# A fused attention and expert block on eight cores: the scores for the maxima by halves of 64 rows, and a new order of calls

## The chip, the cores and the metric

One Trainium2 chip, all eight cores, each with two of the sixteen batches; no core talks to another. The time is device microseconds of the slowest core.

## The reference

x is [16, 512, 256], the context [16, 64, 256] (heads H = 16 of 16 numbers), the feed-forward width F = 1024, with E = 8 low-rank experts of rank 4. All is float32.

```
s   = (q * scale) k^T + (1 - mask) * -10000        # per head, 512 x 64, q from layernorm(x)
x   = x + tanh(g0) * softmax(s) v
n   = layernorm(x);  e = argmax(softmax(n gate^T + gate_b))
h_e = relu(n wi^T + wi_b + (n A_e^T) B_e^T)        # only the expert that won counts
x   = x + tanh(g1) * (h_e wo^T + wo_b)
```

## The kernel before, in words

A core's 1024 rows of x are four units (u, a, f = 0 to 3) of T = 256 rows, two to a batch; a unit is two tiles (t) of 128 rows, the 256 numbers of a row are two halves (k, g) of 128. Matmul operands are float32 in the format fp32r, split into a high and a low part (xh and xl, qh and ql, hh and hl, wi[0] and wi[1]), so that most products are made of three matmuls. There are eight PSUM banks of 512 columns: fb[0..3], sc[0], sc[1], mx, my.

For each unit: layer norm (statistics_x on VectorE, rstd_x on GpSimd, normalize_x on ScalarE), transposes (turn_x, L589), queries (L602), split into qh and ql. Then the softmax needs, for each row and pair of heads, a maximum ahead of the exact scores. `scores_for_max` (L617 to L661) makes approximate scores with rows of x in the output's partitions: qh against km, in which each head's keys stand in its own 16 rows (zero elsewhere). Output i of four is tile t, half g, 512 columns (8 heads x 64 keys) in one bank; `maxima` (DVE, L993) reduces each output to 8 negated maxima, and nm is transposed (turn_max, L663). The mask is added to these scores in two ways:

- units 0 and 1 (`products`, `mask_for_max`, L642 to L649): one matmul of 128 rows and 512 columns for the product and one for the mask (bT, high part in rows 0 to 63, low part in 64 to 127, against `both`, a scaled identity);
- units 2 and 3: for each half of the heads (side) a matmul of 256 columns whose stationary operand qm has the queries in the 64 rows of these heads and the mask in the other 64; km has a one-hot mask in its other rows. SyncE copies mask and queries into qm by DMA (place_mask, L261; place_queries, L268; qm_in and mask_in tell that they landed), ScalarE writes the one-hot rows into km (mask_one_hot, L408).

The exact scores (bias L677, scores L691, subtract_maxima L703) have the keys in the partitions and use 32-row tiles of TensorE: for each g, three sets of four matmuls (r = 0 to 3), each with 32 rows and 256 columns and its own bank, and at the end four more for the maxima. ScalarE takes the exponential of the four banks (probabilities, L495); `values` (L721) multiplies with v in 32-column tiles, one bank i in 64 or two in 128 matmuls of 34 columns; attended_halves and residual (DVE) give x1. The feed-forward part follows: turn_x1 (L737), gate (L747, 32-column tiles) and routing on DVE, turn_lowrank, then per bank `hidden` (hidden_base L767 and hidden_lowrank: 14 matmuls of 256 columns), `hiddens` on ScalarE (relu, hh) and on DVE (hl), and `output` (L803) of 8 x 3 matmuls of 256 columns for each t, written in quarters of 6.

Each engine runs one program, in an order written out by hand at the end of its block: SyncE's DMA issues, GpSimd from L382, ScalarE from L513, TensorE from L813, VectorE from L1084. PE interleaves the attention of unit u+2 and the feed-forward of unit u. A call waits on semaphores of the others (for instance `smax_done.wait(pe, u, i - 2)`), and whatever stands behind it on its engine waits with it. keep_warm (L570) is a matmul whose result nobody reads.

Of the kernel before, what the change touches and what calls it, by code (L numbers as in the profile page):

```python
# [14 lines left out]
F32 = mybir.dt.float32  # L15
# [4 lines left out]
P = 128  # L20
# [4 lines left out]
SK = 64  # L25
# [44 lines left out]
def build(nc, x, kbundle, maskT, wqT, wvT, bv, wiT, woT, lowT, wo_b, y):  # L70
    with ExitStack() as ctx:
# [29 lines left out]
        bT = sb("bT", [P, U * T], F32R)  # L101

# [27 lines left out]
        qm = sb("qm", [P, U - PARTS, SIDES, KT, T], F32R)  # L130
# [38 lines left out]
        mask_in, qm_in = sem("mask_in"), Events(sem("qm_in"), SIDES * DMA, first=PARTS)  # L169
# [7 lines left out]
        bT_hi, bT_done, km_one = sem("bT_hi"), sem("bT_done"), sem("km_one")  # L177
# [38 lines left out]
        def smax_ps(u, i):  # L216
            return (fb[i] if u == 1 or u == 0 and i >= KT else sc[i % KT])[:, :]
# [19 lines left out]
        def mask_rows(side):  # L237
            return side_rows(1 - side)

# [6 lines left out]
        def _(sp):  # L246
# [3 lines left out]
            def copy(dst, src):  # L250
                return sp.dma_start(dst.bitcast(F32), src.bitcast(F32))

# [7 lines left out]

            def place_mask():  # L261
                sp.wait_ge(bT_hi, 2)
                for side in range(SIDES):
                    for u in range(PARTS, U):
                        src = bT[0:SK, cols(u)].unsqueeze(1).to_broadcast([SK, KT, T])
                        copy(qm[mask_rows(side), u - PARTS, side, :, :], src).then_inc(mask_in, DMA)

            def place_queries(u):  # L268
                qh_done.wait(sp, u)
                for side in range(SIDES):  # L270
                    copy(qm[side_rows(side), u - PARTS, side, :, :], qh[side_rows(side), :, :]).then_inc(qm_in.sem, DMA)
# [27 lines left out]
        def _(pool):  # L299
# [79 lines left out]

# [14 lines left out]
            output_bias(0)  # L394
            rstd_x(3)
            output_bias(1)
            for a in range(2, U):
                rstd_x1(a)
                output_bias(a)

        @block.scalar
        def _(act):
# [4 lines left out]

            def mask_one_hot():  # L408
# [160 lines left out]
        def _(pe):  # L569
# [47 lines left out]
            def scores_for_max(u, *tiles):  # L617
                for i in tiles:
# [3 lines left out]
                    elif u > 1:  # L622
                        smax_done.wait(pe, u, i - 2)
# [579 lines left out]
```

## Time and profile before

| | us |
|---|---|
| median of 3 runs (lowest, highest) | 114.05 (107.79, 114.52) |
| the profiled execution, its own time | 106.37 |
| its span, first to last instruction, slowest core | 104.7 |
| spans of the eight cores | 103.3 to 104.7 |
| busy: PE matmuls, PE weight loads, DVE, ACT, POOL | 97.6, 86.1, 62.9, 48.2, 37.2 |

Busy times are inside the span. PE's matmuls are pipelined: a row's duration has the latency in it, and the distance from one start to the next is what a matmul costs in a full stretch.

### The profile page before, as it was taken

Reading aid. Unit: us, or ns where it says so; the run is one execution under the profiler, and the core shown is the slowest. Engines: PE = TensorE matmul, PEld = TensorE weight load, DVE = VectorE, ACT = ScalarE, POOL = GpSimd, SP = SyncE. Lnnn points to the kernel's source line nnn. Section 1 sums busy time; section 2 is a strip of 40 time slices with the busy share of each in tenths; the row PEclk is TensorE's granted clock in tenths of the full one; section 3 lists DMA queues with packets and bytes.
Section 4 is the critical chain, followed back from the end, with each engine's and each line's share of the span. In section 5 each row is a group of like instructions: output and inputs, shape, how many; then the busy total and the mean of one; then the engine's idle time right before and its main releaser. Section 6 shows DMA issues by size and latency. Waiting matters only on the chain.

```text
span 104.7 us, 3244 instructions; the slowest of 8 cores (103.3 to 104.7 us)
## 1 busy us (share of the span) xinstructions
PE 97.6 (93%) x1361; PEld 86.1 (82%) x1361; DVE 62.9 (60%) x185; ACT 48.2 (46%) x91; POOL 37.2 (36%) x70
## 2 busy tenths in 40 slices
PE   4976998999899999999999999999999999999990
PEld 3746664788289899897999998979999999999980
DVE  5653899939935989878042698573128808425301
ACT  4323517698779755915543426404522370144000
POOL 6121669729999088937000004500000450000000
PEclk9999999999999999999999999999999999999999
DMA  1999999500610310001000320010100001100011
GB/s 38 256 235 323 319 272 320 119 0 9 166 34 3 82 31 0 3 0 56 0 0 6 81 76 0 0 50 9 50 6 0 0 0 53 53 0 0 6 50 50
DMA packets 3921, 7.22 MB, mean 69 GB/s; under 512 B 479, under 2 KB 2144, under 8 KB 3778
## 3 DMA queue, kind: packets, MB, share of 16 engines
q1 hardware_dynamic: 3906, 7.01, 23.9%
q8 instruction: 11, 0.18, 0.7%
q14 instruction: 4, 0.03, 0.1%
HBM read 4.91 MB, written 1.05 MB: 57 GB/s over the span
## 4 chain that ended last, share of the span: by engine, by line
PE 72%; DVE 12%; DMA 7%; ACT 4%; issue 2%; SPq 1%; ACTq 0%; DVEq 0%
PE fb L782 8%; PE fb L812 8%; PE fb L783 7%; PE fb L787 7%; PE fb L813 7%; PE fb L814 7%; DMA kb_raw<-kbundle 7%; DVE nm L1000 5%; PE sc L717 4%; PE fb L794 4%; PE fb L699 3%; PE my L744 2%; PE fb L674 2%; PE my L753 2%; PE sc L633 2%
## 5 line engine op out<-in xcount | busy, mean ns | idle before, releaser
L812 PE MATMUL fb<-wo,hh 128*128 128x256 f32 x64 | 19.1, 298 | 0.0
L813 PE MATMUL fb<-wo,hh 128*128 128x256 f32 x64 | 18.0, 282 | 0.0
L814 PE MATMUL fb<-wo,hl 128*128 128x256 f32 x64 | 18.0, 281 | 0.0
L1075 DVE SCALAR_TENSOR_TENSOR hl<-fb,hh 128x512 fp32r<-128x512 f32 x16 | 11.0, 685 | 11.4 <-ACT hh L511 11.4
L511 ACT ACTIVATE hh<-fb 128x512 fp32r<-128x512 f32 x16 | 9.6, 597 | 17.4 <-PE fb L794 17.4
L782 PE MATMUL fb<-x1h,wi 128*128 128x256 f32 x64 | 17.3, 292 | 0.0
L783 PE MATMUL fb<-x1h,wi 128*128 128x256 f32 x64 | 16.5, 280 | 0.0
L787 PE MATMUL fb<-x1l,wi 128*128 128x256 f32 x64 | 12.7, 279 | 0.0
L812 PEld LDWEIGHTS fb<-wo,hh 128*128 128x128 f32 x64 | 12.1, 189 | 0.4
L782 PEld LDWEIGHTS fb<-x1h,wi 128*128 128x128 f32 x64 | 12.1, 189 | 0.2
L813 PEld LDWEIGHTS fb<-wo,hh 128*128 128x128 f32 x64 | 12.2, 190 | 0.0
L814 PEld LDWEIGHTS fb<-wo,hl 128*128 128x128 f32 x64 | 12.2, 190 | 0.0
L783 PEld LDWEIGHTS fb<-x1h,wi 128*128 128x128 f32 x64 | 12.1, 189 | 0.0
L346 POOL TENSOR_TENSOR ve<-mv,eps 128x2 f32<-128x2 f32 x4 | 0.8, 195 | 29.0 <-DVE mv L1029 28.9
L787 PEld LDWEIGHTS fb<-x1l,wi 128*128 128x128 f32 x64 | 9.8, 188 | 0.0
L794 PE MATMUL fb<-ucT,loraB 98*128 98x256 f32 x32 | 9.0, 286 | 0.0
L495 ACT ACTIVATE pT<-fb 128x512 f32<-128x512 f32 x12 | 6.3, 600 | 4.7 <-PE sc L709 4.1
L1081 DVE SCALAR_TENSOR_TENSOR x<-fb,kb_raw,x 128x256 f32<-128x256 f32 x8 | 3.8, 480 | 6.9 <-PE fb L814 6.9
L1000 DVE TENSOR_REDUCE nm<-sc 128x8 f32<-128x512 f32 x10 | 6.7, 684 | 0.7 <-PE sc L633 0.7
L359 POOL TENSOR_TENSOR x<-x,wob_b 128x256 f32<-128x256 f32 x8 | 5.7, 735 | 2.5 <-ACT x1n L464 2.5
L572 PE MATMUL fb<-hh 128*128 128x512 f32 x13 | 5.1, 563 | 1.5 <-DVE hh L1084 1.5
L717 PE MATMUL sc<-vv,pT 128*32 128x34 f32 x512 | 6.2, 199 | 0.0
(160 smaller groups left out, 224.1 us busy)
## 6 DMA issues: line engine op xcount, KB each, us to landing
xt<-x SPq DMA_DIRECT2D x4, 256.0 KB, 8.8
wi_raw<-wiT SPq DMA_DIRECT2D x2, 512.0 KB, 8.9
wo_raw<-woT SPq DMA_DIRECT2D x1, 1024.0 KB, 12.8
y<-x SPq DMA_DIRECT2D x8, 128.0 KB, 1.7
qm<-bT SPq DMA_DIRECT2D x4, 128.0 KB, 2.4
qm<-qh SPq DMA_DIRECT2D x4, 128.0 KB, 2.7
kb_raw<-kbundle SPq DMA_DIRECT2D x1, 431.0 KB, 7.1
lb_raw<-lowT SPq DMA_DIRECT2D x1, 392.0 KB
```

Of the source, the lines that this page charges most:

```text
L495: act.activation(pT[:, a % 2, i:NP:PT, :], pairs_of(scores_ps(a, i)), ACT.Exp, scale=SCALE).then_inc(pT_done.sem, 1)
L511: act.activation(hh[:, 2 * i:2 * i + 2, :], pairs_of(fb[i]), ACT.Relu).then_inc(hh_done.sem, 1)
L717: last = pe.matmul(sc[t][part, j * 2 * VW:(j + 1) * 2 * VW], pT[:, a % 2, j, t * P + q * PR:t * P + (q + 1) * PR], v, start=True, stop=True)
L782: pe.matmul(out, wi[:, 0, k, c], x1h[:, f % 2, k, :], start=k == 0, stop=False)
L783: pe.matmul(out, wi[:, 1, k, c], x1h[:, f % 2, k, :], start=False, stop=False)
L787: pe.matmul(out, wi[:, 0, k, c], x1l[:, f % 2, k, :], start=False, stop=False)
L794: last = pe.matmul(hidden_ps(i), loraB[0:LK, i * P:(i + 1) * P], ucT[0:LK, f % 2, :], start=False, stop=True)
L812: pe.matmul(o, hh[:, i, c], wo[:, i, 0, :], start=i == 0, stop=False)
L813: pe.matmul(o, hh[:, i, c], wo[:, i, 1, :], start=False, stop=False)
L814: last = pe.matmul(o, hl[:, i, c], wo[:, i, 0, :], start=False, stop=i == FT - 1)
L1000: dve.tensor_reduce(nm[:, u % 2, t, :, 2 * g:2 * g + 2], smax_ps(u, i).rearrange("p (r h k) -> p r h k", r=PT, h=2), AX_X, ALU.max, negate ...
L1075: dve.scalar_tensor_tensor(hl[:, 2 * i:2 * i + 2, :], pairs_of(fb[i]), 0.0, hh[:, 2 * i:2 * i + 2, :].bitcast(F32), ALU.max, ALU.subtract) ...
```

## The change

- All four units compute the scores for the maxima alike. Output i = 2t + side: the heads of one half of rows (side), both g beside each other in one bank. `masks_for_max(u, t)` opens both banks with the mask: for units 0 and 1 with 128 rows as before, for units 2 and 3 with 64 rows, side 0 from bT's rows 0 to 63, side 1 from a second copy bM in rows 64 to 127. `products_for_max(u, t)` adds four matmuls of 64 rows and 256 columns, side 0 and 1 by turns, each side in its own bank.
- qm, its eight DMA copies with the waits on them, and mask_one_hot are gone. bias_again on ScalarE writes bM.
- Waits that move with it: masks(u, 0) of units 2 and 3 wait for x1 of the unit before, masks(u, 1) for the maxima of (u, 0); turn_max waits for all four maxima.
- `maxima` writes to other places of nm; its sizes are the same.
- The order of calls is new on GpSimd, ScalarE, TensorE and VectorE. The kinds and numbers of the other calls stay. keep_warm: 13 at the start and 1 + 5 before, 13 and 1 + 5 after, at other places. On DVE the start has statistics_x(0), normalize_x ahead of the constants, and nm's memset between keys_low(0) and (1).

The diff, cut (of the functions that go, L617 to L661, the lines are not repeated):

```diff
+bM = sb("bM", [P, (U - PARTS) * T], F32R)
...
-qm = sb("qm", [P, U - PARTS, SIDES, KT, T], F32R)
...
-    return (fb[i] if u == 1 or u == 0 and i >= KT else sc[i % KT])[:, :]
+    if u == 0:
+        return (fb[2], fb[3], sc[0], sc[1])[i][:, :]
+    return (fb[i] if u == 1 else sc[i % SIDES])[:, :]
...
-    place_mask()
-    place_queries(2)
-    store(0, 0)
-    place_queries(3)
-    store(0, 1)
-    for f in range(1, U):
+    for f in range(U):
...
     keys_low(0)
     wi_low(0)
     rstd_x(2)
+    lowrank_low()
+    rstd_x1(0)
     wi_low(1)
-    rstd_x1(0)
     keys_high(1)
-    lowrank_low()
-    keys_low(1)
+    output_bias(0)
     wo_low(0, 2)
     rstd_x1(1)
     wo_low(4, 6)
-    output_bias(0)
+    keys_low(1)
     rstd_x(3)
+    rstd_x1(2)
     output_bias(1)
-    for a in range(2, U):
-        rstd_x1(a)
-        output_bias(a)
+    output_bias(2)
+    rstd_x1(3)
+    output_bias(3)
...
+    def bias_again():
+        act.wait_ge(m_in[NB - 1], DMA)
+        act.activation(bM[SK:P, :], bt[:, PARTS * T:U * T], ACT.Identity, bias=minus[0:SK, 0:1]).then_inc(bM_done, 1)
...
-            qm_in.wait(act, n - 1)
...
-    hot_heads()
     queries_weight_high()
     first_split_x()
     keys_high(0)
     keys_high(1)
     bias_high(0)
+    tanh_gates()
     split_queries(0)
-    tanh_gates()
+    gate_bias()
+    hot_heads()
     normalize_x(1)
     wi_high(0)
     split_x(1)
     rows_of_maxima(0)
-    probabilities(0, 0, 1, 2, 3)
+    probabilities(0, 0)
+    probabilities(0, 1)
+    probabilities(0, 2)
     split_queries(1)
+    probabilities(0, 3)
+    lowrank_weight()
+    normalize_x(2)
+    split_x(2)
     wi_high(1)
-    normalize_x(2)
-    gate_bias()
-    bias_high(1)
-    split_x(2)
-    lowrank_weight()
     normalize_x1(0)
     rows_of_maxima(1)
     split_x1(0)
-    probabilities(1, 0, 1, 2, 3)
+    probabilities(1, 0)
+    probabilities(1, 1)
+    probabilities(1, 2)
+    bias_high(1)
+    bias_again()
+    probabilities(1, 3)
+    wo_high(0)
     split_queries(2)
-    mask_one_hot()
     lowrank_rows(0)
-    wo_high(0)
+    hiddens(0, 0)
     wo_high(1)
-    hiddens(0, 0)
...
     rows_of_maxima(2)
     normalize_x(3)
-    probabilities(2, 0, 1)
+    probabilities(2, 0)
+    split_x(3)
     lowrank_rows(1)
-    split_x(3)
-    probabilities(2, 2, 3)
+    probabilities(2, 1)
+    probabilities(2, 2)
+    probabilities(2, 3)
     hiddens(1, 0)
...
+    def masks_for_max(u, t):
+        for side in range(SIDES):
+            i = t * SIDES + side
+            if u == 0 and t == 1:
+                pe.wait_ge(kl_done, side + 1)
+            elif u == 1:
+                pT_done.wait(pe, 0, i)
+            elif u > 1 and t == 0:
+                x1_done.wait(pe, u - 1, side)
             elif u > 1:
+                smax_done.wait(pe, u, side)
+            if u == 0 and i == 0:
+                pe.wait_ge(both_done, 1)
+                pe.wait_ge(bT_done, 1)
+            if u == PARTS and t == 0:
+                pe.wait_ge(bT_hi if side == 0 else bM_done, 2 - side)
+            if u < PARTS:
+                rows, mask = slice(0, P), bT[:, cols(u, t)]
+            elif side == 0:
+                rows, mask = side_rows(0), bT[side_rows(0), cols(u, t)]
+            else:
+                rows, mask = side_rows(1), bM[side_rows(1), cols(u - PARTS, t)]
+            pe.matmul(smax_ps(u, i), mask, both[rows, 0, :].unsqueeze(1).to_broadcast([mask.shape[0], HT, SK]), start=True, stop=False)
+
+    def products_for_max(u, t):
+        for g in range(KT):
             if t == 0:
                 qh_done.wait(pe, u, g)
+            if u % PARTS == 0 and t == 0:
+                pe.wait_ge(km_done, by_batch(u) * KT + g + 1)
+            for side in range(SIDES):
+                last = pe.matmul(smax_ps(u, t * SIDES + side)[:, g * T:(g + 1) * T], qh[side_rows(side), g, t * P:(t + 1) * P],
+                                 km[side_rows(side), by_batch(u), g, side_heads(side), :].rearrange("p h k -> p (h k)"),
+                                 start=False, stop=g == KT - 1)
+                if g == KT - 1:
+                    last.then_inc(smax_full.sem, 1)

     def turn_max(a):
         if a == 1:
             x1_done.wait(pe, 0, 0)
         elif a >= PARTS:
             ql_done.wait(pe, a)
-        for t in range(NT):
-            smax_done.wait(pe, a, KT * t + 1)
+        smax_done.wait(pe, a)
+        for t in range(NT):
             last = pe.transpose(nmT_ps[a][:, t * P:(t + 1) * P], nm[:, a % 2, t, :, :].rearrange("p r c -> p (r c)"), ident[:, :])
...
-            if a == 1 or a == 0 and r >= KT:
+            if a == 1:
                 smax_done.wait(pe, a, r)
+            elif a == 0 and r >= KT:
+                smax_done.wait(pe, a, r - KT)
             elif a >= PARTS and r < KT:
                 hl_done.wait(pe, a - PARTS, 2 + r)
             elif a >= PARTS:
                 smax_done.wait(pe, a, r)
-            if a == PARTS:
-                pe.wait_ge(bT_done, 2)
+            if a % PARTS == 0 and r == 0:
+                pe.wait_ge(bT_done, by_batch(a) + 1)
             add_bias(scores_ps(a, r), a)
...
-    queries(0, 0, 1)
+    queries(0, 0)
     keep_warm(my, 1)
-    first_scores_for_max()
+    queries(0, 1)
+    masks_for_max(0, 0)
+    products_for_max(0, 0)
     batch_values()
-    bias(0, 0, 1, 2, 3)
+    masks_for_max(0, 1)
+    products_for_max(0, 1)
+    bias(0, 0)
+    bias(0, 3)
     turn_x(1)
+    bias(0, 2)
+    turn_max(0)
+    bias(0, 1)
     scores(0, 0)
-    turn_max(0)
     scores(0, 1)
     subtract_maxima(0)
-    queries(1, 0, 1)
-    values(0, 0, 1, 2, 3)
-    scores_for_max(1, 0, 1, 2, 3)
+    queries(1, 0)
+    queries(1, 1)
+    values(0, 0)
+    values(0, 2)
+    values(0, 1)
+    keep_warm(my, 1)
+    values(0, 3)
+    keep_warm(my, 1)
+    keep_warm(my, 1)
+    masks_for_max(1, 0)
     turn_x(2)
-    keep_warm(my, 5)
-    bias(1, 0, 1, 2, 3)
+    products_for_max(1, 0)
+    keep_warm(my, 1)
+    masks_for_max(1, 1)
+    keep_warm(my, 1)
+    products_for_max(1, 1)
+    bias(1, 0)
+    bias(1, 1)
+    bias(1, 2)
+    turn_x1(0)
     turn_max(1)
-    turn_x1(0)
-    scores(1, 0, 1)
+    bias(1, 3)
+    scores(1, 1)
+    scores(1, 0)
     subtract_maxima(1)
-    queries(2, 0, 1)
+    queries(2, 0)
+    hidden_base(0, 0)
     gate(0, 0)
     gate(0, 1)
-    hidden_base(0, 0)
+    values(1, 2)
     hidden_base(0, 2)
-    values(1, 0, 1)
+    values(1, 1)
+    queries(2, 1)
+    values(1, 0)
+    values(1, 3)
     turn_lowrank(0)
     hidden_base(0, 4)
-    values(1, 2, 3)
     hidden_base(0, 6)
     rest_of_hidden(0, 0)
-    scores_for_max(2, 0)
+    masks_for_max(2, 0)
+    products_for_max(2, 0)
     rest_of_hidden(0, 1)
-    scores_for_max(2, 1)
     rest_of_hidden(0, 2)
-    scores_for_max(2, 2)
     rest_of_hidden(0, 3)
     turn_x1(1)
-    scores_for_max(2, 3)
+    masks_for_max(2, 1)
+    products_for_max(2, 1)
     output(0, 0, quarter(0))
+    output(0, 1, quarter(0))
     output(0, 0, quarter(1))
-    turn_max(2)
+    output(0, 1, quarter(1))
+    bias(2, 0)
     output(0, 0, quarter(2))
     gate(1, 0)
     gate(1, 1)
+    bias(2, 1)
     output(0, 0, quarter(3))
-    bias(2, 0, 1, 2, 3)
-    scores(2, 0, 1)
+    bias(2, 2)
+    turn_max(2)
+    bias(2, 3)
+    output(0, 1, quarter(2))
+    scores(2, 1)
+    turn_lowrank(1)
+    scores(2, 0)
     subtract_maxima(2)
-    output(0, 1, quarter(0))
     turn_x(3)
-    output(0, 1, quarter(1))
-    turn_lowrank(1)
-    output(0, 1, quarter(2))
     output(0, 1, quarter(3))
     hidden(1, 0)
-    values(2, 0, 1)
-    queries(3, 0, 1)
+    queries(3, 0)
+    values(2, 0)
+    values(2, 2)
+    values(2, 1)
+    values(2, 3)
+    queries(3, 1)
     hidden(1, 1)
-    values(2, 2, 3)
+    masks_for_max(3, 0)
     hidden(1, 2)
+    products_for_max(3, 0)
+    output(1, 0, quarter(0))
     hidden(1, 3)
-    output(1, 0, quarter(0))
-    scores_for_max(3, 0, 1)
+    masks_for_max(3, 1)
+    products_for_max(3, 1)
+    turn_x1(2)
     output(1, 0, quarter(1))
-    scores_for_max(3, 2)
     output(1, 0, quarter(2))
-    scores_for_max(3, 3)
-    turn_x1(2)
+    output(1, 1, quarter(0))
+    bias(3, 2)
+    bias(3, 0)
+    bias(3, 1)
+    turn_max(3)
+    bias(3, 3)
+    gate(2, 0)
+    scores(3, 1)
+    scores(3, 0)
+    subtract_maxima(3)
+    gate(2, 1)
     output(1, 0, quarter(3))
-    turn_max(3)
-    output(1, 1, quarter(0))
     output(1, 1, quarter(1))
-    gate(2, 0)
-    gate(2, 1)
-    bias(3, 0, 1, 2, 3)
-    scores(3, 0, 1)
-    subtract_maxima(3)
     output(1, 1, quarter(2))
+    output(1, 1, quarter(3))
     turn_lowrank(2)
-    output(1, 1, quarter(3))
+    values(3, 0)
+    values(3, 1)
+    values(3, 2)
+    values(3, 3)
     hidden(2, 0)
-    values(3, 0, 1)
     hidden(2, 1)
-    values(3, 2, 3)
     hidden(2, 2)
     hidden(2, 3)
+    turn_x1(3)
     output(2, 0, quarter(0))
+    output(2, 1, quarter(0))
     output(2, 0, quarter(1))
     output(2, 0, quarter(2))
-    turn_x1(3)
     output(2, 0, quarter(3))
-    output(2, 1, quarter(0))
-    output(2, 1, quarter(1))
     gate(3, 0)
     gate(3, 1)
+    output(2, 1, quarter(1))
     output(2, 1, quarter(2))
     output(2, 1, quarter(3))
...
+    maxima(0, 0)
     split_queries(0)
-    maxima(0, 0, 1, 2, 3)
     for h in range(2):
         dve.memset(vv[h * SK:(h + 1) * SK, :, :, h, HD], 1.0).then_inc(vone_done, 1)
+    maxima(0, 1)
+    maxima(0, 2)
+    maxima(0, 3)
+    split_x(1)
     values_out()
-    split_x(1)
+    dve.memset(uc[:, :, :].bitcast(F32), 0.0).then_inc(uc_clear, 1)
     statistics_x(2)
-    dve.memset(uc[:, :, :].bitcast(F32), 0.0).then_inc(uc_clear, 1)
+    split_queries(1)
     dve.wait_ge(ones_done, 1)
     dve.wait_ge(uc_clear, 1)
     dve.tensor_copy(uc[:, :, 0:LK:LK - 1], ones[:, :].rearrange("p (t c) -> p t c", c=2)).then_inc(ones_done, 1)
-    split_queries(1)
-    attended(0)
-    maxima(1, 0, 1, 2, 3)
+    attended_halves(0)
+    residual(0, 0)
+    residual(0, 1)
+    attended_statistics(0)
...
     output(0, 1)
+    attended_halves(2)
+    residual(2, 0)
+    residual(2, 1)
     hiddens(1, 0)
+    attended_statistics(2)
+    maxima(3, 0)
+    maxima(3, 1)
+    hiddens(1, 1)
     split_queries(3)
-    hiddens(1, 1)
-    attended(2)
-    hiddens(1, 2, 3)
-    maxima(3, 0, 1, 2, 3)
+    hiddens(1, 2)
+    maxima(3, 2)
+    hiddens(1, 3)
+    maxima(3, 3)
     split_x1(2)
+    routing(2)
```

At the end of TensorE's order, `output(3, 0)` and `output(3, 1)` are cut into quarters, with quarter 0 of (3, 1) first.

## Rows read from the trace of the kernel before

**Rows 1.** The page: span; busy us of each engine, share, instructions.
```profile
span 104.7 us, 3244 instructions; the slowest of 8 cores (103.3 to 104.7 us)
...
PE 97.6 (93%) x1361; PEld 86.1 (82%) x1361; DVE 62.9 (60%) x185; ACT 48.2 (46%) x91; POOL 37.2 (36%) x70
```
**Rows 2.** Windows by stage: length, busy (x instructions) by engine, PEclk, DMA share, GB/s.
```profile
20.00:32.40 12.40, 11.84 (x211) 9.19 (x210) 8.36 (x26) 10.82 (x21) 9.70 (x14) 1.00 0.22 50
32.40:60.00 27.60, 27.52 (x529) 25.52 (x528) 17.89 (x55) 15.68 (x30) 11.79 (x18) 1.00 0.09 24
60.00:102.00 42.00, 41.86 (x532) 39.81 (x530) 21.68 (x64) 13.35 (x25) 5.23 (x12) 1.00 0.07 23
```
**Rows 3.** The chain that ended last, three pieces: start, us, what.
```profile
15.66 1.29 DVE nm L1000 x2
...
26.70 1.89 DVE nm L1000 x3
...
102.01 0.48 DVE x L1081
```
**Rows 4.** Timeline of PE around the scores of unit 2: start, us, instruction.
```profile
47.66 0.63 PE L674 MATMUL sc<-bT,both 128*128 128x512 f32 x2
48.22 0.39 PE L699 MATMUL fb<-qh,km 32*128 32x256 f32 x2
...
48.44 0.28 PE L699 MATMUL fb<-ql,km 32*128 32x256 f32 x2
...
48.56 0.27 PE L699 MATMUL fb<-qh,kml 32*128 32x256 f32 x1
...
49.36 0.39 PE L812 MATMUL fb<-wo,hh 128*128 128x256 f32 x1
49.59 0.28 PE L813 MATMUL fb<-wo,hh 128*128 128x256 f32 x1
```
**Rows 5.** Timeline of PE: batch values; matmuls of unit 1's maxima.
```profile
13.82 1.02 PE L584 MATMUL my<-wv_raw,kb_raw 128*128 128x256 f32 x4
...
15.39 0.74 PE L674 MATMUL fb<-bT,both 128*128 128x512 f32 x2
...
22.89 0.50 PE L644 MATMUL fb<-km,qh 128*128 128x512 f32 x1
...
24.85 0.60 PE L599 MATMUL mx<-ident,xn 128*128 128x128 f32 x4
```
**Rows 6.** Timeline of PE where its step is too long in the full stretch.
```profile
42.22 0.28 PE L794 MATMUL fb<-ucT,loraB 98*128 98x256 f32 x1
42.58 0.84 PE L744 MATMUL my<-ident,x1n 128*128 128x128 f32 x4
43.17 0.48 PE L633 MATMUL sc<-km,qm 128*128 128x256 f32 x2
...
64.60 0.28 PE L814 MATMUL fb<-wo,hl 128*128 128x256 f32 x1
64.99 0.50 PE L633 MATMUL sc<-km,qm 128*128 128x256 f32 x2
65.33 0.28 PE L812 MATMUL fb<-wo,hh 128*128 128x256 f32 x1
```
**Rows 7.** Timelines of ACT and DVE in the start.
```profile
19.87 2.06 ACT L495 ACTIVATE pT<-fb 128x512 f32<-128x512 f32 x4 [0.58 <-PE fb L709]
...
26.04 1.05 ACT L442 ACTIVATE loraB<-lb_raw 98x1024 fp32r<-98x1024 f32 x1
...
23.56 0.36 DVE L1007 RECIPROCAL rs<-sc 128x16 f32<-128x16 f32 x2
```
**Rows 8.** An ACT group; DMA issues (KB, us to landing); a PE group.
```profile
L413 ACT ACTIVATE km<-both 64x512 fp32r<-64x512 f32 x2 | 1.3, 630 | 0.1
...
qm<-qh SPq DMA_DIRECT2D x4, 128.0 KB, 2.7
...
L633 PE MATMUL sc<-km,qm 128*128 128x256 f32 x16 | 3.2, 292 | 0.1
```

More of the change, by code:

```diff
@@ L235, in side_rows @@
             return slice(side * SK, (side + 1) * SK)
-        def mask_rows(side):
-            return side_rows(1 - side)
         def side_heads(side):
@@ L259, in load_mask @@
                 sp.dma_start(bt[:, part], maskT[:, part]).then_inc(m_in[b], DMA)
[L261 to L271, printed above, removed]
             load_x(0)
@@ L406, in hot_heads @@
                 act.activation(hot[:, :, :, :].rearrange("p g h k -> p (g h) k"), heads, ACT.Copy).then_inc(one_hot, 1)
-            def mask_one_hot():
-                act.wait_ge(both_done, 1)
-                act.wait_ge(km_done, KT * NB)
-                for side in range(SIDES):
-                    r, h = mask_rows(side), side_heads(side)
-                    act.activation(km[r, NB - 1, :, h, :], both[r, 0, :].unsqueeze(1).unsqueeze(1).to_broadcast([SK, KT, SH, SK]),
-                                   ACT.Copy).then_inc(km_one, 1)
             def keys_high(t):
@@ L615, in queries @@
                     last.then_inc(q_full.sem, 1)
-            def scores_for_max(u, *tiles):
-                for i in tiles:
-                    t, g = i // KT, i % KT
-                    if u > 1 and i < 2:
-                        x1_done.wait(pe, u - 1, i)
-                    elif u > 1:
-                        smax_done.wait(pe, u, i - 2)
-                    if u == 1:
-                        pT_done.wait(pe, 0, i)
-                    out = smax_ps(u, i)
-                    if u >= PARTS:
-                        if i == 0:
-                            qm_in.wait(pe, u)
-                            pe.wait_ge(mask_in, SIDES * PARTS * DMA)
-                            pe.wait_ge(km_one, SIDES)
-                        for side in range(SIDES):
-                            last = pe.matmul(out[:, side * T:(side + 1) * T], qm[:, u - PARTS, side, g, t * P:(t + 1) * P],
-                                             km[:, by_batch(u), g, side_heads(side), :].rearrange("p h k -> p (h k)"), start=True, stop=True)
-                        last.then_inc(smax_full.sem, 1)
-                        continue
+            def masks_for_max(u, t):
[7 more added lines that the diff above has]
+                        x1_done.wait(pe, u - 1, side)
+                    elif u > 1:
+                        smax_done.wait(pe, u, side)
[11 more added lines that the diff above has]
+                    pe.matmul(smax_ps(u, i), mask, both[rows, 0, :].unsqueeze(1).to_broadcast([mask.shape[0], HT, SK]), start=True, stop=False)
@@ L935, in _ @@
             hidden(3, 3)
-            output(3, 0, range(FT))
-            output(3, 1, range(FT))
+            output(3, 1, quarter(0))
+            output(3, 0, quarter(0))
+            output(3, 0, quarter(1))
+            output(3, 0, quarter(2))
+            output(3, 0, quarter(3))
+            output(3, 1, quarter(1))
+            output(3, 1, quarter(2))
+            output(3, 1, quarter(3))
         @block.vector
@@ L994, in maxima @@
                 for i in tiles:
-                    t, g = i // KT, i % KT
+                    t, side = i // SIDES, i % SIDES
                     smax_full.wait(dve, u, i)
@@ L1154, in _ @@
             output(2, 1)
-            hiddens(3, 0, 1, 2, 3)
+            hiddens(3, 0)
+            hiddens(3, 1)
+            hiddens(3, 2)
+            hiddens(3, 3)
             output(3, 0)
```

94 lines of the change are left out of this document (46 added, 48 removed).

## The prediction

> **What bounds the kernel now.** I read the page first, then the chain that ended last, the windows by stage, and last TensorE's own timeline. The page gives a span of 104.7 us with TensorE (PE) busy 93%, while VectorE (DVE) has 60%, ScalarE (ACT) 46% and GpSimd (POOL) 36% [rows 1]. By stage, PE is busy 27.52 of 27.60 us and 41.86 of 42.00 us between 32.4 and 102 us; from 20 to 32.4 us ACT is nearly as full as PE (10.82 and 11.84 of 12.40); the granted clock is 1.00 in all of them, the higher of its two levels [rows 2]. So there are two regimes. Up to about 32 us the chain runs mostly through DVE and ACT; the maxima of units 0 and 1 stand on it, the last of them ending at 16.95 and 28.6 [rows 3]. From 32.4 us the end is set by how many steps PE has to make, and what is put on PE or taken from it there moves the end. After the last matmul come 0.48 us of DVE [rows 3] and the store. The execution itself took 106.37 us, 1.67 more than its span; the sum below starts from that. It is 7.68 us (6.7%) under the median of the runs shown, 114.05, and 1.42 under the lowest, 107.79. My figure is on the scale of the 106.37.
>
> **The matmuls of the maxima.** The unit of cost is the step from start to start, not the listed duration. A group of 256 columns follows the one before after 0.12 us (48.44 to 48.56) [rows 4]; I use 0.118. For 512 columns I use 0.235: eight of them with a first step about 0.1 too long take 1.96 us [rows 5]. Before, unit 1 has eight of 512 columns, which run from 22.89 to 24.85 [rows 5]; unit 0 has the same. Units 2 and 3 have eight of 256 columns each = 0.94 us at 0.118. After, every unit has four mask matmuls of 512 columns and eight products of 256, the products with 64 rows each. The trace has none with 64 rows. The nearest are those with 32: four of them go to four banks as one group, and the groups start 0.12 us apart (48.44, 48.56); all eight groups, 32 matmuls, fit between 48.22 and 49.36 [rows 4]. So four cost as one. I therefore take a pair of 64-row matmuls in two banks as one step, 0.118 for 256 columns and 0.235 for 512. That is the lower bound too, since no group of the trace goes below the step of its columns; the upper bound is two steps, one after the other.
> Units 2 and 3: masks two pairs x 0.235 + products four pairs x 0.118 = 0.94 us, exactly what they replace. Units 0 and 1: masks 4 x 0.235 + products 0.47 = 1.41, against 1.96 in unit 1, so 0.5 us less each, but in the regime where PE waits anyway.
>
> **The price of changing the tile shape.** This is the term that speaks against the change. Around the scores of unit 2, from the third bias matmul at 47.66 to the second full matmul at 49.59, 1.93 us pass [rows 4]. In it are two of 512 columns (0.47), eight groups of four (0.94) and one full matmul (0.12): 1.53. The other 0.40 us are the way into the 32-row shape and back: 0.09 before the first group (48.13 would be due, it is 48.22), 0.10 after it (48.22 to 48.44), and the rest on the way out, of which 0.11 after the first full matmul (49.36 to 49.59). I price every excursion like this one, into 64-row tiles and into the 32-column tiles of values and gates alike: 0.40, with bounds 0.2 (only one side of it shows) and 0.45.
> Before, units 2 and 3 compute their maxima in the full shape, with no excursion. After, from queries(2) on: masks and products (2,0) together, (2,1) together, masks (3,0), products (3,0) apart because hidden(1,2) stands between them, (3,1) together: five. scores(2,1) and scores(2,0) are parted by turn_lowrank(1): one more. Removed: the second group of values in unit 2 and in unit 3. Unit 1 keeps three excursions (gate joins values(1,2), but values(1,1) and (1,0)+(1,3) are parted); gate(2,0), scores(3), gate(2,1) make four changes of shape, as the gates and scores of unit 2 and 3 did before when they stood apart. Sum: (6 - 2) x 0.40 = +1.6 us, all in the regime where PE sets the end.
> The Trainium skill ("TensorE: Matmul & The Clock Gate", Part 3, measured speedup) gives 3.07 times for four packed 32-row matmuls, not 4. By that, packed work costs 1.30 of a step; the 1.88 us of units 2 and 3 would then be 0.56 us longer and the time 107.9 instead of 107.3. This trace shows 0.12 for the four against 0.12 for one [rows 4], so my sum takes no part of it.
>
> **What the new order takes away.** PE's waits in the full stretch, each against its usual step (0.12, or 0.11 for a transpose) [rows 6]: 42.22 to 42.58 is 0.24 too long and the four transposes to 43.17 are 0.15 too long (they wait for the normalized x1 of unit 1); 64.60 to 64.99 is 0.27 and the next two 0.10 too long (they wait for a maximum, DVE L1000). Together 0.76 us; these are the longest of them. In the new order masks(3,1) have output(1,0) quarter 0 and hidden(1,3), 6 and 14 steps of 0.12, so 2.4 us, between them and products(3,0), against two maxima of 0.65 each: covered. turn_x1(1) has 0.2 us more on PE ahead of it, and ScalarE's normalize_x1(1) no longer stands behind hiddens(0,1) and (0,2). I take 0.7 of the 0.76 (bounds 0 and 0.76).
>
> **The start.** I went down the new order with the same durations. bias_low, statistics and split stay where they were to 0.1 us. batch_values now stands between the two halves of unit 0's maxima and takes 13.82 to 15.39 = 1.57 us [rows 5], so the products (0,1) end near 16.5 and the last maximum near 17.9, against 16.94 now. In return bias(0,0), (0,3), (0,2) and turn_x(1) are done in that gap, so only turn_max, one bias, 24 + 8 strips remain: ScalarE begins the exponentials at about 19.65 instead of 19.87 [rows 7]. split_queries(1) goes ahead of the fourth one: VectorE is at the reciprocals of unit 0 near 23.2 instead of 23.56 [rows 7]. But turn_x(2) now stands between the masks and the products of (1,0) and waits for xn(2), which ends near 24.8 because lowrank_weight (1.05 us [rows 7]) is ahead of it on ScalarE; the maxima of unit 1 therefore end near 28.8 against 28.57. The rest (turn_x1 ahead of turn_max) gives 0.2 back. Net 0.0 at gate(0,0), which I put at 32.4 as now; bounds -0.9 (turn_x(2) is not late and the 0.4 at the reciprocals is kept, with the 0.5 of PE work saved in unit 1) and +0.6 (a second of these shifts adds up).
>
> **Edits at nothing.** ScalarE loses two writes of the one-hot mask into km (2 x 0.63) [rows 8] and gains bias_again, half the elements of the two together; ScalarE is busy 15.68 of 27.60 us there [rows 2]. SyncE loses eight copies of 128 KB, landing 2.7 us after issue for the queries [rows 8]; nobody waited for them: the sixteen matmuls that read them show 0.1 us of idle time in all, [rows 8], and DMA's share there is 0.09 [rows 2]. The maxima read the same 512 columns and write 8 numbers: 0.65 each as now (two in 1.29) [rows 3]. hot_heads and the memset of nm move into gaps of ScalarE and VectorE ahead of 15 us. On GpSimd, lowrank_low now stands ahead of rstd_x1(0), which costs that some 0.2 us, and keys_low(1) behind all of wo_low: first needed at scores(2,1) near 51 us, done near 45. Tightest cover: ScalarE has three exponentials of unit 2 behind split_x(3) and lowrank_rows(1), in all 4 x 0.51 [rows 7] and about 1.0 for the two, 3.0 us and their latencies, against 3.7 us of PE work before values(2) (turn_x(3), a quarter, hidden(1,0), queries(3,0): 4 + 6 + 14 + 6 steps and a change of shape); if it is missed, 0.2 to 0.5 us come on top.
>
> **Sum.** 106.37 + 1.6 - 0.7 + 0.0 = 107.3 us.
>
> **The rivals.** (a) *The halves do not overlap* (slower). If the second 64-row matmul starts only when the first is through, units 2 and 3 pay 4 x 0.235 + 8 x 0.118 = 1.88 instead of 0.94 each: +1.9, and the start about +0.3: 109.5, or +2.9%. It decides from the point where the step between the two of a pair is over 0.1 us. Against it: the 32-row groups [rows 4]. For it: no row has 64. (b) *The start gains, and the excursions hide in waits*: part of the five new excursions falls where PE would have waited, say half of the 1.6, all of the 0.76 goes, and the start gives 0.6: 106.37 + 0.8 - 0.8 - 0.6 = 105.8. For it: the order places masks next to waits; against it: there is only 0.76 us of long waits to hide in. (c) *A new wait on DVE's or ACT's queue*: maxima(3,0) and (3,1) stand ahead of hiddens(1,1) on VectorE, which output(1,0) quarter 1 waits for. I find 1.7 us of cover. If it and values(2) both fail by 0.7 the time is 107.3 + 1.4 = 108.7. (d) *Removing copies and one-hot writes frees the start of the full stretch*, 104 or less: nothing in the rows waits for them.
>
> **How the numbers follow.** Forecast (106.6 to 108.0) 0.50; (a) 0.09; (b) 0.20; (c) 0.16; (d) 0.05. The low end, 105.3, takes in (b) with the low price of an excursion; the high end, 109.5, (a). About 0.1 lies outside. A change of 2%, 2.1 us, is about what a measurement of this kernel can tell from none. Faster by that (under 104.2) takes (d) and the tail of (b): 0.08. Slower (over 108.5) takes (a), half of (c) and a tail of the forecast: 0.18. Within: 0.74.
>
> **What would show it.** In the profile after: two mask matmuls of 64 rows starting within 0.01 us, and pairs of products 0.12 apart; a step of about 0.21 instead of 0.12 on either side of each such block in units 2 and 3; no gap before masks(3,1) and turn_x1(1), which stand in [rows 6] now; the last maximum of unit 0 near 17.9, of unit 1 near 28.8; gate(0,0) near 32.4; the last matmul near 102.9. I am wrong if the full stretch is no longer than now (excursions free), if it is over 2 us longer (no overlap or a new wait), or if gate(0,0) comes more than 1 us from 32.4.

## The result, and the profile after

The changed kernel takes 108.02 us (median; 107.2 to 109.0) beside 107.70 for the kernel before on the same chip. The comparison gives 1.010 times the time of before, with an interval of 1.007 to 1.013: slower by 1%, little, but clear of noise. The medians lie closer because each has disturbed executions in it, which the ratio leaves out. The forecast was 107.3 on a scale where before is 106.37, so 1.009, and it gave 0.74 to a time within 2% of before.

The size is nearly the forecast's; the terms are not. The profiled execution of after took 109.0 us, and its cores differ, so the first view is the one by core: span and mean granted clock.

```profile
core 0: 105.2 us, clock 1.000
core 1: 105.5 us, clock 1.000
core 2: 106.6 us, clock 0.982
...
core 4: 105.1 us, clock 1.000
core 5: 105.6 us, clock 0.996
core 6: 107.3 us, clock 0.983
```

The page shows the slowest core, 6: TensorE's busy time and count, its clock in 40 slices, and the queue that brings TensorE's instructions (packets, MB, share).

```profile
span 107.3 us, 3261 instructions; the slowest of 8 cores (105.1 to 107.3 us)
...
PE 98.5 (92%) x1377; PEld 86.6 (81%) x1377; DVE 63.1 (59%) x185; ACT 47.2 (44%) x90; POOL 37.7 (35%) x70
...
PEclk9999999996699999999999999999999999999999
...
q8 instruction: 11, 0.18, 0.7%
```

Two slices, from 24 to 29.5 us, have the granted clock at six tenths. Cores 0, 1, 4 and 5 don't have this, and the sizes below are read there. Windows by stage of core 1 of after, the core that [rows 2] are of:

```profile
20.00:32.40 12.40, 11.05 (x207) 8.02 (x206) 8.94 (x27) 9.07 (x18) 9.18 (x13) 1.00 0.03 8
32.40:60.00 27.60, 27.43 (x528) 25.08 (x527) 18.24 (x59) 14.51 (x27) 11.38 (x17) 1.00 0.04 12
60.00:102.00 42.00, 42.00 (x539) 40.05 (x538) 21.61 (x61) 14.44 (x28) 6.62 (x14) 1.00 0.05 15
```

Against [rows 2] the later stages are as full as before, while in the first PE is busy 0.79 us less and ACT 1.75 less. The page gives PE 16 matmuls more (1377 against 1361 [rows 1]).

"Matmul 215" and the like below are counts from TensorE's first matmul, and the times of single matmuls and packets are from the traces themselves.

**The new matmuls.** Timeline of PE on core 0 of after: masks and products (2,0) within hidden (start, us, instruction).

```profile
39.11 0.28 PE L779 MATMUL fb<-ucT,loraB 98*128 98x256 f32 x1
39.32 0.50 PE L631 MATMUL sc<-both,bT 64*128 64x512 f32 x1
39.32 0.50 PE L631 MATMUL sc<-both,bM 64*128 64x512 f32 x1
39.66 0.39 PE L640 MATMUL sc<-km,qh 64*128 64x256 f32 x4
39.98 0.39 PE L779 MATMUL fb<-ucT,loraB 98*128 98x256 f32 x1
40.20 0.28 PE L767 MATMUL fb<-x1h,wi 128*128 128x256 f32 x1
```

The two masks of 64 rows start together (4 ns apart in the trace), 0.21 us after the full matmul ahead of them, and the four products fit in 0.32 us: a step of 0.11 between the two pairs, and 0.21 with the way out. From 39.11 to 40.20 it is 1.09 us for work of 0.12 + 0.235 + 0.235 + 0.12 = 0.71, so this excursion costs 0.38. The four products (3,0), alone between two blocks, on the same core:

```profile
62.16 0.28 PE L779 MATMUL fb<-ucT,loraB 98*128 98x256 f32 x1
62.37 0.50 PE L640 MATMUL sc<-km,qh 64*128 64x256 f32 x4
62.80 0.38 PE L797 MATMUL fb<-wo,hh 128*128 128x256 f32 x1
63.02 0.28 PE L798 MATMUL fb<-wo,hh 128*128 128x256 f32 x1
```

0.86 us for 0.12 + 0.235 + 0.12: again 0.39, for two steps of useful work (here the two pairs are 0.22 apart, not 0.11: the first step in the new shape is the long one, as above the 0.34 behind the masks instead of 0.235).

**The full stretch.** From gate(0,0) to the last output matmul, cores 0, 1, 4 and 5, means of the steps in the trace:

```
                          before   after
length                     69.15   69.64   +0.49
changes of tile shape      23      31      +8
what they cost              3.43    4.80   +1.37  (0.15 each)
waits over the usual step   1.98    0.48   -1.50
all other steps            63.74   64.36   +0.6
```

The length and the counts are plain. Where the price of a change ends and a wait begins is a choice: counted by another rule the same traces give +1.2 for the changes and -1.2 for the waits, so the two sizes are good to some 0.3 us.

**The start.** Here is the surprise. Timeline of PE and DVE on core 0 of after ([idle before <- what ended it]; "issue": nothing that the profile shows):

```profile
21.33 0.49 PE L564 MATMUL my<-hh 128*128 128x512 f32 x1
...
21.91 0.27 PE L702 MATMUL sc<-vv,pT 128*32 128x34 f32 x8
...
23.33 0.40 PE L702 MATMUL sc<-vv,pT 128*32 128x34 f32 x24 [1.15 <-issue]
23.66 0.73 PE L564 MATMUL my<-hh 128*128 128x512 f32 x2
23.67 0.42 DVE L1038 RECIPROCAL rs<-sc 128x16 f32<-128x16 f32 x2 [1.24 <-PE sc L702]
```

PE stops in the middle of values(0,3), whose operands are all there, and goes on 1.35 us after the last start (21.98). VectorE's reciprocals, and so the x1 of unit 0, wait behind it. On core 0 of before the same thing is in the trace:

```profile
20.61 1.00 PE L717 MATMUL sc<-vv,pT 128*32 128x34 f32 x95
22.64 0.38 PE L717 MATMUL sc<-vv,pT 128*32 128x34 f32 x19 [1.03 <-issue]
```

In both kernels the matmul behind the gap is the one at index 215, on every core where there is a gap; and in both, a packet of 16 KB on the "instruction" queue q8 ends 1.1 to 1.6 us ahead of it. The page of before is that of core 1, the one core whose gap was hardly there (0.25 us), and so the one on which this could not be seen.

### The profile page after: what moved, and what is told of

Read it like the earlier page. It is cut to its first block, busy times and chain, and to the rows that moved or that the text cites. A ratio compares the mean times of both kernels' runs of the same rounds, so it can differ in the third digit from the quotient of the medians.

```text
span 107.3 us, 3261 instructions; the slowest of 8 cores (105.1 to 107.3 us)
## 1 busy us (share of the span) xinstructions
PE 98.5 (92%) x1377; PEld 86.6 (81%) x1377; DVE 63.1 (59%) x185; ACT 47.2 (44%) x90; POOL 37.7 (35%) x70
## 4 chain that ended last, share of the span: by engine, by line
PE 82%; DMA 6%; DVE 5%; issue 2%; ACT 1%; SPq 1%; ACTq 0%
PE fb L767 8%; PE fb L797 8%; PE fb L798 7%; PE fb L799 7%; PE fb L768 7%; PE fb L772 7%; DMA kb_raw<-kbundle 6%; PE sc L702 4%; PE fb L779 4%; PE fb L684 3%; PE sc L631 2%; PE mx L604 2%; PE fb L631 2%; PE fb L657 2%; DVE nm L1030 2%
## 5 line engine op out<-in xcount | busy, mean ns | idle before, releaser
L797 PE MATMUL fb<-wo,hh 128*128 128x256 f32 x64 | 18.7, 293 | 0.0
L324 POOL TENSOR_TENSOR ve<-mv,eps 128x2 f32<-128x2 f32 x4 | 1.3, 319 | 27.8 <-DVE mv L1057 27.8
L702 PEld LDWEIGHTS sc<-vv,pT 128*32 128x32 f32 x512 | 5.3, 109 | 2.7 <-issue 1.7
```

The source lines that it names most:

```text
L702: last = pe.matmul(sc[t][part, j * 2 * VW:(j + 1) * 2 * VW], pT[:, a % 2, j, t * P + q * PR:t * P + (q + 1) * PR], v, start=True, stop=True)
L797: pe.matmul(o, hh[:, i, c], wo[:, i, 0, :], start=i == 0, stop=False)
```

## The experiments

**1 and 2. The load of wo later.** Theory A: a block of TensorE's instructions comes too late, since its packet stands behind the last input loads. Rival: values wait for data, and the new order causes it. One line, in the changed kernel (1) and in the kernel before (2):

```diff
             load_x(3)
+            x1_done.wait(sp, 0)
             sp.dma_start(wo_raw[:, :, :], ...)
```

> The changed kernel, with the load of wo (1 MB, and wo_b behind it) issued only when unit 0's x1 is there, so the input loads end some us earlier. Theory A (instruction supply): matmul number 215 of TensorE waits for a block of its instructions whose fetch stands behind the input loads (fetch at 20.7 to 22.0 us, matmul 2.35 us later, against 19.3 to 20.3 before). Then here the fetch starts at 19.5 or earlier, the gap in values(0, 3) shrinks from 1.1-1.6 us to under 0.5, gate(0,0) comes about 1 us earlier against the key matmuls (23.7 instead of 24.8 after them), and the time is that of the kernel before: ratio 1.000 (0.997 to 1.003). Theory B (the order of calls costs the start: turn_x(2), split_queries(1) and lowrank_weight stand in the way): gate(0,0) stays at 24.8 after the keys, ratio 1.01.

> The kernel before with the same late load of wo. Theory A: its own gap at matmul 215 (0.4 to 1.0 us on most cores) goes; VectorE waited only 0.2 us for it there, so 0.2 to 0.5 us: ratio 0.996. Theory B: nothing waits for instructions, ratio 1.000.

Measured: 106.35 us, 0.995 (0.992 to 0.998) of before, for the changed kernel; 106.86 us, 0.998 (0.995 to 1.001), for the kernel before. The packet starts at 18.7 to 20.0 us instead of 20.7 to 22.0, and the gap is gone. Core 0 of run 1, same stretch:

```profile
21.82 0.46 PE L703 MATMUL sc<-vv,pT 128*32 128x34 f32 x32
22.21 0.73 PE L565 MATMUL my<-hh 128*128 128x512 f32 x2
```

and on its page the clock never falls:

```profile
span 105.2 us, 3261 instructions; the slowest of 8 cores (103.8 to 105.2 us)
...
PEclk9999999999999999999999999999999999999999
```

gate(0,0) comes 23.6 to 23.7 us after the first key matmul on all eight cores (24.55 to 25.16 on cores 0, 1, 4 and 5 of after). Operands and order are those of after, so the rival falls. With wo out of the way the changed kernel is not slower than the one before.

Run 2 shows less than its ratio suggests, since the edit has a price of its own there. wo_b comes late with wo, and VectorE stands waiting for it ahead of the routing; core 0 (next are VectorE's and TensorE's lines):

```profile
32.01 1.01 DVE L961 TENSOR_SCALAR wob_b<-wob_b,kb_raw 128x256 f32<-128x256 f32 x1 [1.48 <-DMA wob_b<-wo_b]
34.96 0.36 PE L762 MATMUL my<-identr,uc 128*128 128x128 f32 x2 [0.84 <-DVE uc L1070]
```

The stretch from gate(0,0) to the last output matmul is 70.0 to 70.2 us on the five cores where TensorE waits like this, and 69.2 to 69.5 on the other three. So the kernel before with the block in time and nothing else changed was not measured.

**3. The new maxima in the old order.** Undoes the order alone, on all four engines; a piece of TensorE's:

```diff
             rest_of_hidden(0, 2)
-            rest_of_hidden(0, 3)
-            turn_x1(1)
             masks_for_max(2, 1)
             products_for_max(2, 1)
+            rest_of_hidden(0, 3)
...
```

> The new masks and products (64-row halves, bM instead of qm, no copies) in the order of calls of the kernel before. Forecast's accounts: four excursions into 64-row tiles in units 2 and 3 at 0.34 to 0.40 us each, +1.4 to 1.6, and the long waits of the kernel before stay, so the stretch from gate(0,0) to the last matmul is 70.5 (before 69.1, changed 69.5 to 69.8). If the start's loss comes from the order alone gate(0,0) is 23.7 us after the keys; if it comes from the fetch it depends on where the fetch falls: ratio 1.013 with no loss in the start, 1.02 with it.

Measured: 110.39 us, 1.029 (1.019 to 1.039), where 1.013 or 1.02 was expected. The stretch takes 71.4 to 71.6 us where 70.5 was expected, the changes of shape 6.45 us in it (a mask that waits counts in one), other waits 1.17. That is 2.3 us over before, against 0.49 in the new order: with blocks of 64 rows the old order is too tight, and the order is what pays for them. The late block is in this run as well: gate(0,0) comes 23.9 to 27.3 us after the keys.

**4. The old maxima in the new order.** In the full shape, with qm, its copies and mask_one_hot:

```diff
-            masks_for_max(3, 0)
             hidden(1, 2)
-            products_for_max(3, 0)
+            scores_for_max(3, 0, 1)
...
```

> The maxima as before (qm with its copies, one-hot rows in km, full 128-row matmuls) in the new order of calls. If the price of the excursions is real (five of 0.34 us) the stretch from gate(0,0) is 69.6 - 1.7 = 67.9 us, plus up to 0.5 where scores_for_max(2, 0) waits for the copied queries; if the excursions hide in waits it stays at 69.6. Start: theory B (order) and theory A (fetch behind the loads) both leave gate(0,0) near 24.8 after the keys. Ratio 0.994 with the price real, 1.010 without.

Measured: 111.94 us, 1.049 (1.040 to 1.057), where I had expected a gain. The excursions did go (21 changes, 2.88 us), but core 0 shows what came:

```profile
59.69 0.84 ACT L485 ACTIVATE qh<-mx,kb_raw 128x256 fp32r<-128x256 f32 x2
...
60.55 1.10 SPq L251 DMA_DIRECT2D qm<-qh  x2
...
63.52 0.77 PE L653 MATMUL sc<-km,qm 128*128 128x256 f32 x2 [2.69 <-issue]
```

qh is ready at 60.53, the copies are issued at 60.55 and 61.1 and land 2.3 us after issue, and PE stands still for 2.7 us. This gap too is called "issue" and is at the same count on all eight cores, by chance again 841 (see run 8). But the packet of instructions had ended 5.6 to 6.3 us earlier, and on every core PE starts 0.09 us after the second copy lands: here it is the data. The gap has a sequel, the lower clock on seven of the cores for 3.4 or 6.8 us. Core 0:

```profile
64.00:68.00 4.00, 4.00 (x21) 4.00 (x20) 3.27 (x6) 0.00 (x0) 0.00 (x0) 0.50 0.02 4
```

The stretch is 72.7 to 74.1 us on these cores and 71.8 on core 3, which kept its clock there. (Cores 1, 2, 3 and 6 had also lost 1.4 us before matmul 214, with the lower clock for 3.4 us.) In the new order queries(3) come just ahead of their maxima. "Nobody waited for them", as the prediction has it of the copies, held in the old order alone; as its calls stand, the new one can't be had with them.

**5. The changed kernel again.** Unedited, to see how much the start scatters.

> The changed kernel, unedited, beside the next three on one chip: where does the fetch of TensorE's block fall this time? Theory A says matmul 215 starts 2.3 to 2.5 us after the fetch starts whenever it is late, and gate(0,0) moves with it: if the fetch is near 21 us, gate(0,0) is 24.6 to 25.2 us after the key matmuls; on a core where it falls at 19.5, 23.7. Ratio 1.005 to 1.013.

Measured: 109.08 us, 1.013 (1.004 to 1.023). Core 2 has no gap (gate(0,0) 23.69 after the keys), cores 6 and 4 have 24.8 and 25.1, cores 0, 1 and 5 26.2 to 26.8 at a clock of 0.98; the stretch is 69.4 to 70.1 on all. Part of that scatter is the next but one block, late in the same way: a gap of 0.3 to 0.6 us in the values at matmul 467, 1.3 to 1.6 us behind its packet's end (cores 0, 1 and 2 here; 5 and 7 of after; six cores of run 1).

**6 and 7. Fewer excursions.** Masks and products (3,0) together, and turn_lowrank(1) no longer between the scores of unit 2: four changes of shape fewer. Run 7 has the later wo as well.

```diff
             scores(2, 1)
-            turn_lowrank(1)
             scores(2, 0)
             subtract_maxima(2)
+            turn_lowrank(1)
...
-            masks_for_max(3, 0)
             hidden(1, 2)
+            masks_for_max(3, 0)
             products_for_max(3, 0)
```

> The changed kernel with masks(3,0) put next to products(3,0) and turn_lowrank(1) behind both scores of unit 2: two excursions (four changes of shape) fewer, nothing else. At the 0.17 us for a change that the changed kernel shows in the mean, the stretch from gate(0,0) to the last matmul is 0.7 us shorter (68.9 instead of 69.6); at the 0.20 of the forecast 0.8. Rival: the changes hide in waits, then it stays at 69.6. Ratio to the changed kernel beside it 0.993.

> Both edits: the late load of wo and the two excursions fewer. If both causes are real and lie in different stretches they add up: 0.9947 - 0.007 = 0.988 of the kernel before; if one covers the other it stays at 0.994.

Measured: run 6 107.26 us, 0.997 (0.991 to 1.003) of before; run 7 106.04 us, 0.985 (0.979 to 0.991), the fastest of all. In both the four changes give back 0.62 us (4.79 to 4.17), and the stretch is 68.7 to 69.4. The cores of run 7 take 103.2 to 104.1 us, all at clock 1.00. Beside run 5, on the same chip, run 6 is 0.984 and not the 0.993 expected; the start is in that too, as its block came earlier (its packet ended 12.8 to 14.2 us after the keys, against 12.5 to 15.1). Run 7 beside run 6 gives what the later wo is worth to the changed kernel: 0.988. (The interval of each of the three ratios is 0.006 to 0.01 to either side.)

**8. Twenty-four small matmuls ahead of everything.** Is it the count of instructions that sets the place, or something in values?

```diff
-            keep_warm(fb[3], WARM)
+            keep_warm(fb[3], WARM - 2)
+            for _ in range(24):
+                pe.matmul(fb[3][:, 0:16], warm[:, 0:P], warm[:, 0:16], ...)
```

> The changed kernel with 24 matmuls of 16 columns at the start in place of two of the 13 warm ones: 22 matmuls more ahead of everything, so that the end of TensorE's block falls 22 matmuls earlier in the program. If the stall sits at a count of instructions it is again at matmul 215, which is now in values(0) 22 matmuls ahead of its place in the changed kernel. If the fetch waits behind the input loads it still starts near 21 us and gate(0,0) is no earlier, 0 to 0.3 us later (24.7 to 25.2 after the keys). If the fetch follows TensorE's own position it starts up to 1 us earlier and gate(0,0) comes near 24.0.

Measured: 112.59 us, 1.046 (1.036 to 1.056). Where there is a gap in the start, on six cores, it is still at index 215, which is 22 matmuls earlier in the kernel's work: the count sets the place. gate(0,0) comes 23.8 to 24.6 us after the keys. Two costs come beside it. In the start the clock is at its lower level for 3.4 us on seven cores (on none in after), and the first key matmul comes 9.2 to 12.3 us into the span, against 7.7 to 8.4 in after. The other, not expected, is a second gap at index 841, on all cores, of 2.1 to 3.0 us. Core 4:

```profile
57.42 0.83 PE L702 MATMUL sc<-vv,pT 128*32 128x34 f32 x76
60.87 0.58 PE L604 MATMUL mx<-xh,wq 128*128 128x256 f32 x1 [2.62 <-issue]
61.25 0.41 PE L605 MATMUL mx<-xl,wq 128*128 128x256 f32 x1
61.46 0.41 PE L606 MATMUL mx<-xh,wq 128*128 128x256 f32 x1
```

A q8 packet runs there from 57.49 to 59.47, and PE goes on 1.40 us after its end; behind the gap the steps are 0.21 us, with the clock at its lower level. This gives the rule for the packets. 841 is 215 + 5 x 125.2, and in the traces a packet starts mostly between 1 us ahead of and 3 us behind the matmuls 90, 215, 340, 466 and so on, the one for the matmuls from 215 near 90, the one for those from 841 near 716. So a packet holds the instructions of some 125 matmuls with their weight loads, and it is fetched about when the one ahead of it begins. At the usual step of 0.12 us 125 matmuls are 15 us, and nothing is seen of it. In values a matmul takes 0.01 us. The padding made the block from 716 to 840 one of these alone, 125 of them (103 in after), and PE was through it in 1.1 us (3.6 in after).

**9 and 10. Kernel or execution?** Before and after once more, one profile each.

> The kernel before, unedited. Open is whether the late block of instructions ahead of TensorE's matmul 215 belongs to the changed kernel or to the execution: in the one profile of the kernel before the block's packet starts 0.7 to 1.6 us after matmul 90 (at 19.3 to 20.3 us), in the two of the changed kernel 1.5 to 3.2 us after it (19.8 to 22.0 us). If it belongs to the kernel: all eight cores again under 1.7 us after matmul 90, gate(0,0) 23.5 to 23.9 us after the first key matmul, and full clock. If to the execution: cores spread to over 2 us as in the changed kernel, with gate(0,0) 24.5 or later on those, and some at a lower clock. Time 107 to 108.5 in both cases.

> The changed kernel, unedited, a third profile. If the late block belongs to the kernel: most cores over 2 us after matmul 90, gate(0,0) 24.5 to 26.5 us after the first key matmul. If to the execution: as likely under 1.7 us on all cores, gate(0,0) near 23.7, and a time near 106.5. In every core the stretch from gate(0,0) to the last output matmul at full clock is 69.4 to 70.1 us, and the matmul that follows a stall starts 1.3 to 1.5 us after the end of the packet.

Measured: 106.63 and 106.53 us, with 105.85 for the kernel before run beside them. The times and places in the start, in us after the first key matmul, are from the traces (last column: from matmul 215 to gate(0,0)):

```
kernel, core        matmul 214  packet ends  matmul 215  gate(0,0)  215 to gate
before 0                 13.46        13.24       14.68      23.90         9.22
before 1 (page)          13.46        12.30       13.71      23.59         9.88
before again 0           13.45        13.00       14.12      23.56         9.44
before again 2           13.46        13.87       15.24      24.46         9.22
after 0                  14.16        14.00       15.51      24.79         9.28
after 5                  14.27        14.43       15.89      25.16         9.27
after 6 (page)           14.27        14.45       15.89      26.33        10.44
after third 3            14.28        12.84       14.29      23.70         9.41
after third 5            14.27        13.33       14.80      24.08         9.28
```

Both kernels obey one line. Where matmul 215 is late, gate(0,0) follows it by 9.2 to 9.3 us at full clock; where it is not, the floor is 23.5 in before and 23.6 to 23.7 in after. Core 3 of run 10, where the block came in time, has no idle time at values(0,3):

```profile
22.03 0.46 PE L702 MATMUL sc<-vv,pT 128*32 128x34 f32 x32
22.42 0.73 PE L564 MATMUL my<-hh 128*128 128x512 f32 x2
22.45 0.40 DVE L1038 RECIPROCAL rs<-sc 128x16 f32<-128x16 f32 x2
```

So most of the late block belongs to the execution: before has it too (core 2 of run 9, 24.46) and after can be without it. On the mean of its cores the packet ended 12.8 and 13.2 us after the keys in the two profiles of before, and 14.3, 14.0 and 13.1 in the three of after. Five profiles don't say whether the change makes it later; that stays open. In the pair on this chip, with gaps of 1.8 us at most and full clocks in both, the cores of after take 0.5 us more than those of before on the mean (104.35 against 103.86), about what the stretch and the floor give.

## Why the prediction was right and wrong

**Where it failed: the start, "Net 0.0 at gate(0,0)", with bounds of -0.9 and +0.6.** The walk down the new order was sound for data: with the block in time gate(0,0) is 0.1 us later than before (floors above). It had no term for instructions. On cores 0, 1, 4 and 5 of the profile after, gate(0,0) is 24.55 to 25.16 us after the first key matmul against 23.59 on the page's core before: +1.0 to +1.6, beyond the bound. Runs 1 and 8 name the cause: TensorE stood 1.1 to 1.6 us at matmul 215 for a block of its instructions. Before has such a gap too, mostly shorter (0.25 to 1.2 us in its first profile, up to 1.8 in run 9), so the missing term is a difference that varies from one execution to the next. The keys happened to come 0.94 us earlier on core 1 (7.93 against 8.87, a load), which hides most of it on the absolute scale: 32.84 there, against the 32.4 I gave. The mark I had set, 1 us from 32.4, would not have caught it.

The Trainium skill ("Runtime: NRT & Kernel Launch", Instruction fetch mechanics) says that instructions are refilled in 16 KiB blocks of 256, the next one fetched while the current one runs, and that the cost of a crossing is mostly hidden. The trace agrees in the size (11 packets of 16 KB) and in the count (250 matmuls and weight loads from 215 to 340). The hiding it shows nearly throughout for full matmuls; in the values a crossing took from nothing to 3.0 us.

**The matmuls of the maxima.** Right. Two of 64 rows in two banks cost one step, the lower bound I took. Rival (a), 109.5, is out: the step between the two of a pair is 1 to 12 ns, and it needed 100.

**The price of changing the shape.** The count was exact, 8 changes more. The price of the eight was 0.20 each by the forecast and 0.17 measured: +1.37 instead of +1.6.

**What the new order takes away.** Under-sized: -0.7 forecast, -1.5 measured. I listed two places; the trace also loses small ones, such as the steps of 0.1 at the maxima from qm and at the transposes of x1. Another +0.6 is spread over other steps and I can't place it. The stretch came out at +0.49 where the first two terms gave +0.9.

**The sum.** +0.9 for the stretch and 0.0 for the start were the sum; +0.5 and some +0.1 to +1.6, by core and execution, took their place, and of eight cores the slowest counts. How much of the second is the change's own is open (runs 9 and 10). The total came near 1% by luck: the stretch was put 0.4 us too high and the start too low, and with +0.9 us in it the forecast should have been told as "a little slower" and not as "no change".

**The rivals.** (b) and (d) needed a gain in the start: there was none, and even with the block in time (run 1) gate(0,0) is at 23.6 to 23.7 us, where the first profile of before has 23.5 to 23.9. Nor did half of the excursions' price hide. (c), a new wait on DVE's or ACT's queue in the full stretch, did not come: 0.48 us of waits are left there.

**Edits at nothing.** The removed copies were free to remove, but not idle: run 4 shows that in the new order they would have cost 2.7 us at one place, and the clock behind it.

**Marks of the profile.** The last maximum of unit 0 ended at 17.2 on core 1 (forecast 17.9, less 0.94 for the earlier keys: right). The maxima of unit 1 ended at 28.93 (forecast 28.8, which was to be 27.9 on that clock: 1.0 late, the gap).

## What to carry to other kernels

Read the profile by core before the page, and look for idle time put down to "issue": a wait that no operand explains, at the same count of instructions on every core, can be a block of instructions on its way. Two of these signs are not enough, as run 4 shows: look whether a packet on the instruction queue ended 1.1 to 1.6 us ahead of the gap's end, and whether a DMA landed just before it. A late block costs most where many tiny instructions follow each other and where big loads are still under way, so keep the last big input load behind that place (here one wait on SyncE took the changed kernel from 1.010 to 0.995 of before), and look who waits for what comes with it (wo_b in run 2). Price excursions into another tile shape by the whole way in and out, and put small blocks of one shape side by side.

## What the runs showed of the hardware

- A packet of TensorE's instructions (q8, 16 KB) takes 0.9 to 2.0 us; where PE waits for it, it goes on 1.1 to 1.6 us after the packet's end. With wo's load out of the way (runs 1, 2 and 7) the first packet starts from 0.7 us ahead of matmul 90 to 0.9 behind it; with the load, in the profiles of before and after, 0.4 to 3.4 us behind it.
- After some of these gaps the granted clock fell, to 0.50 for 3.4 us on most such cores. Windows of core 2 of after, whose gap was 1.64 us, and of core 0, whose gap was 1.35:

```profile
20.00:24.00 4.00, 2.48 (x132) 1.88 (x133) 2.15 (x9) 3.86 (x8) 2.12 (x5) 1.00 0.22 20
24.00:28.00 4.00, 4.00 (x38) 2.86 (x27) 2.98 (x12) 1.01 (x2) 2.41 (x4) 0.57 0.02 4
28.00:32.00 4.00, 3.89 (x38) 2.59 (x40) 2.83 (x5) 2.26 (x5) 3.59 (x4) 1.00 0.00 0
```

  PE was idle 1.5 of the 4 us ahead of it, and 0.57 is near the lower of the two levels. On core 0 the clock stays at 1.00:

```profile
24.00:28.00 4.00, 4.00 (x22) 2.51 (x20) 3.96 (x13) 1.76 (x3) 2.69 (x6) 1.00 0.01 4
```

  Cores with the lower clock have gate(0,0) 10.4 us after matmul 215 instead of 9.3 (after and run 5). The length of the gap alone doesn't decide: with 1.62 to 1.64 us core 5 of after and core 4 of run 5 kept their clock and cores 3 and 6 of after did not; in run 3 core 3 lost it after 1.45 us and cores 1 and 6 kept it after 2.0. Nor is it the changed kernel's alone. In the executions that the ratios of the runs use, at 0.98 were 20 of 136 cores of before on the chip of run 1, and 18 of 72 of before beside 8 of 24 of the changed kernel on that of run 5; in the first comparison 11 of 144 of after. With wo later it was none of 80, of 80 and of 48 (runs 1, 2 and 7).
